# Two of the broadcast key rows of a graph network made by a transpose instead of a product with the identity

## The diff under test

The eight calls (32 matmuls in the program) that multiply the broadcast column with the identity become transposes of the same broadcast column, with the same operands, output and semaphores.

```diff
             def row_two(b):
...
                 for i in range(NB):
-                    mm = nc.tensor.matmul(row_of(k)[:, i * P:(i + 1) * P], xl2[:, i, D + 1:D + 2].to_broadcast([P, P]),
-                                          ident[:], start=True, stop=True)
+                    mm = nc.tensor.transpose(row_of(k)[:, i * P:(i + 1) * P],
+                                             xl2[:, i, D + 1:D + 2].to_broadcast([P, P]), ident[:])
                 mm.then_inc(s_row, 1)
...
             def key_row(q):
...
                 for i in range(NB):
-                    mm = nc.tensor.matmul(ps_turn[:, 0, i * P:(i + 1) * P], col[:, graph(q), 1, i:i + 1].to_broadcast([P, P]),
-                                          ident[:], start=True, stop=True)
+                    mm = nc.tensor.transpose(ps_turn[:, 0, i * P:(i + 1) * P],
+                                             col[:, graph(q), 1, i:i + 1].to_broadcast([P, P]), ident[:])
                 mm.then_inc(q_row, 1)
```

## The computation

```python
# first network, second layer (one head)
e = leaky_relu(asrc[:, :, None, :] + adst[:, None, :, :], 0.2)
attn = softmax(where(mask, e, NEG_INF), axis=1)
# second network, each of its 3 layers
scores = si[:, :, None] + sj[:, None, :] + attn_b[l]
scores = where(scores >= 0, scores, 0.2 * scores)
attn = softmax(where(mask, scores, -inf), axis=-1)
agg = einsum('bij,bjd->bid', attn, x)
h = layernorm(x + agg)
x = layernorm(h + gelu(h @ W1 + b1) @ W2 + b2)
```

## The kernel as it stood

| what | value |
|---|---|
| median of 3 runs | 368.36 us (368.14 to 376.44) |
| profiled execution, its time | 368.6 us |
| its span on the slowest core | 366.9 us (360.4 to 366.9 over the cores) |
| PE busy | 319.7 us, 87% |
| DVE, ACT, POOL busy | 63%, 63%, 53% |
| granted TensorE clock, mean of this core | 0.960 |
| chain that ended last | PE 28%, DVE 20%, POOL 17%, ACT 7% |

### Its profile

One profiled execution on the slowest core, in us unless ns is written; L12 is line 12 of the kernel. 1 busy time (PEld: TensorE's weight loads), 2 busy tenths in 40 slices (PEclk: granted clock), 3 DMA queues, 4 the chain that ended last, 5 costly groups with the idle time before them and its releaser, 6 DMA issues.

```text
span 366.9 us, 5488 instructions; the slowest of 8 cores (360.4 to 366.9 us)
## 1 busy us (share of the span) xinstructions
PE 319.7 (87%) x1812; PEld 256.7 (70%) x1812; DVE 229.7 (63%) x690; ACT 232.6 (63%) x454; POOL 194.8 (53%) x184
## 2 busy tenths in 40 slices
PE   7869799888898799868999999999999999973970
PEld 6334344554656689757999898989888988973860
DVE  1578984998579556291695279248905891692156
ACT  1299767877936774768469657954994697532410
POOL 1033632338065800672556956793699469639532
PEclk9989999999999699999999999999999999995995
DMA  6939962117140100000100010010000000000101
GB/s 182 266 97 175 263 225 57 57 31 167 34 109 8 58 3 0 2 0 7 53 0 2 4 55 1 3 57 2 0 2 1 2 0 3 1 1 2 57 0 57
DMA packets 10572, 18.72 MB, mean 51 GB/s; under 512 B 1840, under 2 KB 3760, under 8 KB 10544
## 3 DMA queue, kind: packets, MB, share of 16 engines
q1 hardware_dynamic: 10544, 18.38, 18.7%
HBM read 17.33 MB, written 1.05 MB: 50 GB/s over the span
## 4 chain that ended last, share of the span: by engine, by line
PE 28%; DVE 20%; POOL 17%; issue 7%; ACT 7%; POOLq 0%; DVEq 0%; ACTq 0%
POOL x_state L523 5%; POOL x_state L526 5%; PE ps_c L1572 4%; DVE scrap L801 4%; POOL g_lo L512 4%; PE ps_d L1527 4%; PE ps_d L1449 3%; PE ps_d L1572 3%; PE ps_a L1553 2%; DVE wt_a L826 2%; PE ps_c L1527 2%; DVE scrap L740 2%; POOL w_lo L508 2%; DVE stats_q L840 2%; PE ps_c L1470 2%
## 5 line engine op out<-in xcount | busy, mean ns | idle before, releaser
L512 POOL TENSOR_TENSOR g_lo<-elu_t,g_hi 128x512 fp32r<-128x512 f32 x48 | 60.8, 1288 | 18.6 <-ACT elu_t L1207 18.6
L1207 ACT ACTIVATE g_hi<-ps_a,ffb 128x512 fp32r<-128x512 f32 x36 | 25.3, 703 | 38.4 <-PE ps_a L1558 38.4
L517 POOL TENSOR_TENSOR rstd_q<-var_q,half 128x2 f32<-128x2 f32 (+1 forms) x27 | 19.8, 735 | 54.0 <-DVE var_q L847 54.0
L1553 PE MATMUL ps_a<-h_hi,w_hi 128*128 128x256 f32 (+1 forms) x96 | 34.0, 365 | 1.3 <-ACT elu_t L1207 1.3
L492 POOL TENSOR_SCALAR wt_bc<-wt_bc,inv 128x512 f32<-128x512 f32 x20 | 15.1, 777 | 33.7 <-DVE inv L691 33.7
L1553 PE MATMUL ps_a<-h_hi,w_lo 128*128 128x256 f32 (+1 forms) x96 | 32.0, 344 | 0.0
L1207 ACT ACTIVATE elu_t<-ps_a,ffb 128x512 f32<-128x512 f32 x36 | 25.1, 697 | 5.3 <-POOL g_lo L512 5.3
L1572 PE MATMUL ps_d<-w_hi,g_lo 128*128 128x256 f32 x96 | 19.8, 288 | 8.5 <-POOL g_lo L512 8.1
L1558 PE MATMUL ps_a<-h_lo,w_hi 128*128 128x256 f32 (+1 forms) x96 | 25.1, 343 | 0.0
L492 POOL TENSOR_SCALAR wt_a<-wt_a,inv 128x512 f32<-128x512 f32 x12 | 8.5, 722 | 29.8 <-DVE inv L687 19.0
L508 POOL TENSOR_TENSOR w_lo<-w_stage,w_hi 128x512 fp32r<-128x512 f32 x16 | 21.3, 1360 | 2.2 <-DVE shift_q L834 2.2
(11 more groups left out here) (197 smaller groups left out, 978.0 us busy)
## 6 DMA issues: line engine op xcount, KB each, us to landing
w_stage<-in_ff_w SPq DMA_DIRECT2D x16, 256.0 KB, 7.2
w_stage<-in_adjT SPq DMA_DIRECT2D x8, 256.0 KB, 8.1
adj_in<-in_adj SPq DMA_DIRECT2D x8, 256.0 KB, 3.7
adj_in<-in_ff_w SPq DMA_DIRECT2D x8, 256.0 KB, 2.7
xT<-in_xT SPq DMA_DIRECT2D x2, 512.0 KB, 5.7
wg<-in_gat_w SPq DMA_DIRECT2D x2, 512.0 KB, 6.8
x<-in_x SPq DMA_DIRECT2D x2, 512.0 KB, 11.2
out<-x SPq DMA_DIRECT2D x4, 256.0 KB, 2.2
```

The source lines that it names most:

```text
L512: nc.gpsimd.tensor_tensor(g_lo[:, c, :], whole[:, c % 2, :], g_hi[:, c, :].bitcast(F32), ALU.subtract).then_inc(q_glo, 1)
L517: nc.gpsimd.tensor_tensor(rstd[:, which, cols], var[:, which, cols], half[:, cols], ALU.pow)\
L1207: nc.scalar.activation(out, ff_bank(c), ACT.Gelu, bias=ffb[:, l * FB + c:l * FB + c + 1]).then_inc(q_gelu, 1)
L1553: nc.tensor.matmul(out, w1(w, l, k, c), h_hi[:, k, nodes], start=(k == 0 and w is w_hi), stop=False)
```

## Expected

It took a cross-engine chain (VectorE dot products, key row, masked scores, aggregation) as the bound, with feed-forward filling TensorE. 7 x 0.45 + 1.1 = 4.2 us, two thirds counted, 2.8 us, gave 365.6 us, between 363.2 and 368.6.

## On the chip

The kernel now needs 0.96% less time.

The kernel with the change takes 364.34 us (median of 5 runs, 363.95 to 365.23) against 368.36 us before; the ratio, for which the kernel before was run twice more, is 0.9904, 95% interval 0.9879 to 0.993, a gain of about 3.5 us. The profiled execution took 363.95 us. The change acts on all eight broadcast rows, two in the first network and six in the second, and not on two as the title has it.

What follows compares the result with a forecast made beforehand.

Steps and rivals of the forecast that it cites:

- a row costs 0.45 us less, seven times: Broadcast rows except the second graph's: four transposes take 0.44 us against 0.89 for eight products, saving 0.45 us each.
- about 1.1 us: Second graph's row at 123.20 us, at the lower clock: 2.08 us there, about 0.9 as four transposes.
- 4.2 us if everything counts: Whole kernel: 7 x 0.45 + 1.1 = 4.2 us saved if every piece counts.
- two thirds: Share of the 4.2 us expected to count, 2.8 us; some runs into GpSimd and waits for VectorE.
- three rows on the chain that ended last: Prediction's reading of the profile before: the rows lie on that chain at three of the eight places.
- The 2.12 us for which TensorE stood idle ahead of this row: Idle time of TensorE ahead of one row, cited beside the claim that rows lie on the chain.
- the prediction's 2.8 us: Whole kernel: forecast gain, about two thirds of the 4.2 us sum.
- The rival: Broadcast-column transposes issue no faster than two matmuls, and shifted engine order costs collisions: 371 us; no separate chance given.
- its collision with GpSimd or VectorE: Rival's cost in each step from the shifted order of the engines: some 0.5 us, six times.

## Afterwards

### Why the prediction was right, and which term of it was off

The forecast was 365.6 us within 363.2 to 368.6, from "a row costs 0.45 us less, seven times", "about 1.1 us" for the row at the lower clock, 4.2 us if everything counts, and two thirds of that. Measured were 364.34 us, 4.0 us below 368.36, or 3.5 us by the ratio (0.9904, interval 0.9879 to 0.993).

The main cause is that a float32 product with the identity is two matmul passes and a transpose is one. Of the 1812 matmuls 32 went, and a row of four blocks went from 0.89 to 0.45 us. The key rows inside the second network's feed-forward that VectorE waits for bring most of it. With the six key rows alone transposed, the mean span over the cores with a granted clock above 0.94 fell by 1.6 us (362.61 to 361.02 us) on a chip where the full change brought 1.9 us (to 360.74). When the key rows of four steps were made with eight transposes in place of four, 0.87 of the 1.07 us that three steps had gained were lost again.

The price of a row, 0.45 us, was right. The share that counts was mis-sized, and it is not one share:

- In the steps 2 to 4, 0.36 us of 0.45 came through, 1.07 us in three steps (103.37 to 102.30 us). This is more than the two thirds assumed. VectorE takes the other 0.1 us: it is normalizing until just after the shorter row ends, so its masked maximum begins 1.03 us after the row's start and not 0.93. The row had been the thing waited for, 0.26 us of VectorE's idle time in each step; it is now hidden.
- The last key row gave 0.50 us up to the last transposes of its own step (on the slowest core 23.56 us after the row's start before, 23.06 after). How much of that reaches the end is not shown. The stretch from this row to the end took 71.46 us in the mean over eight cores before and 71.15 after, 0.3 us less, but between the cores it ran from 70.73 to 71.97 us before, and with the row left a product and only the two rows of the first network transposed it was 71.16 us on six cores.
- "Seven times" was too many. The prediction read three rows on the chain that ended last, from lines with gaps between them; the whole chain holds six of the eight. The two that are not on it are the first two key rows, and on the slowest core they gave nothing. The first took 11.00 us before and 11.01 after to the next row; VectorE came to its scores only 3.72 us after the row's start in both kernels. Behind the second, 33.99 us before and 34.00 after on the slowest core, VectorE normalized four blocks first and came to the scores 1.94 us after the row's start in both. On three other cores this row had run at the lower clock and was waited for, by 0.27 us; in the mean over eight cores its stretch fell by 0.08 us, from 34.17 to 34.09. The 2.12 us for which TensorE stood idle ahead of this row, which the prediction named, say that TensorE waited, and not that anything waited for the row. The first graph's row in the head network is on the chain and gave 0.13 us of its 0.45; what takes the rest was not looked for.
- "About 1.1 us" for the second graph's row was a term of one core. On cores at the full clock that stretch fell by 0.1 us, from 32.16 to 32.07 us. On the slowest core it fell by 2.07 us; that core had a mean granted clock of 0.67 in the window of 120 to 127 us before and 0.76 after. Three of eight cores had a stretch of 34.9 to 35.0 us before; after, three had one of 32.9 to 33.7 us. With only the two rows of the first network transposed the mean over cores fell by 0.8 us on one chip, and adding them to the key rows gave 0.28 us, with an error of 0.26, on another.

The terms that every core shows sum to 1.3 us (0.13 + 0.09 + 1.07), or 1.6 us with 0.3 for the last row; the mean over cores fell by 1.9 us, and the time of the slowest core by 3.5 us. The difference between the last two is thus not explained by the rows' work: in the profiled executions 1.13 us lie ahead of the first changed instruction and 2.07 us in the stretch at the lower clock. Whether the change itself shortens that stretch beyond 0.1 us stays open. It did not make it rarer: over the profiles of all kernels 17 of 28 cores above a clock of 0.94 had a long stretch with this row a transpose and 7 of 20 with it a product. The spread between cores also differs from execution to execution by as much as the gain (0.5 to 5.1 us between the slowest core and the mean, in twelve executions of the kernel before). So it is in part luck that the prediction's 2.8 us came close: two rows and most of the 1.1 us were counted too much, and the spread between cores, which was not in the sum, made up for them.

The rival, that a transpose of a broadcast column issues no faster than the two passes, fell: 0.45 against 0.89 us. No step grew in the mean over cores either, as its collision with GpSimd or VectorE would have it.

Two forecasts made during the experiments missed. With four more transposes behind the row, three steps took 0.38 us more than after the change, where one theory said about 1.1 and the other nothing. By these numbers TensorE's stream lies only about 0.3 us of a step below GpSimd's path, as an estimate (0.44 us of added work, 0.13 us of added time), so a change that helps one of them soon meets the other. And that the two rows of the first network bring at most 0.5 us in the mean held on one chip (0.28 us) and not on the other (0.8 us).

### What to carry to other kernels

Where a float32 product with the identity only moves or spreads data, a transpose of the same operand halves its passes; count the instructions of the line against the calls in the program to see it. Count the saving only where something waits for the piece: the whole chain shows it, and idle time ahead of the piece does not (here 2.12 us of it, and no gain on the slowest core). A saving on a link of the chain is worth its full price only until the next engine in line is the one that is busy: look at what that engine does when the shorter piece ends (here 0.45 us became 0.36). And a gain read on the slowest of eight cores should be split by stretches and compared with the mean over cores before it is put down to the change.

### What the runs showed of the hardware

A 128x128 float32 product whose stationary operand is a broadcast column is recorded as two matmuls of 275 ns with two weight loads of 190 ns, the transpose as one matmul of 273 ns and one weight load of 137 ns; started one behind the other, passes of either kind are 0.11 us apart at the full clock, so the gain of the transpose is twofold. The Trainium skill, page "TensorE: Matmul & The Clock Gate", section "Terms", says that Trainium2's transpose mode is four times faster for FP32; against a product with the identity the measurement decides, and it is two. The same page's section "Part 4: PE-mode transpose" says that the full rate does not engage for transposes. Short groups between matmuls do run at it here: four transposes for each row, and the eight of the kernel that writes the row twice, ran 0.11 us apart like the products, at a granted clock of 1.00. Whether a long stream of transposes alone would do so, no run here shows.
